# Attention values in rounded high and low parts, split by VectorE and GpSimd; scan operands copied to PSUM; MLP scales made in the scan

## The chip, the cores and the metric

One core of one Trainium2 chip runs the kernel. The metric is the device time of one execution in microseconds (us), lower is better. Engines are named as in the profile: PE is TensorE (PEld its weight loads), DVE is VectorE, ACT is ScalarE, POOL is GpSimd, SP is SyncE, whose queue issues the DMAs.

## What is computed

Two layers over 2048 rows of 128 columns. Each layer adds a normalised attention-like part and then a normalised feed-forward part to the residual x:

```python
x = x + _layernorm(_L0_attn_ref(_layernorm(x), ...))   # 32-head state-space scan, chunks of 128 rows
x = x + _layernorm(_L0_ffn_ref(_layernorm(x), ...))    # gated MLP with ternary weights and scales s1, s2, ...
x = x + _layernorm(_L1_attn_ref(_layernorm(x), ...))   # causal attention, one head
x = x + _layernorm(_L1_ffn_ref(_layernorm(x), ...))    # 8 experts, routed
```

The MLP's first step is `silu(x w1 * s1) * (x w2 * s2)`. The attention, on which most of the change bears, is:

```python
Q, K, V = X @ Wq, X @ Wk, X @ Wv                       # 64, 64 and 128 columns
attn = softmax(where(causal, Q @ K.T, -inf) / sqrt(64))
return attn @ V
```

## The kernel before

A tile is 128 rows, so there are NT = 16 tiles. `project` and `decays` make the scan's inputs, `scan` runs the chunks, then come `mlp`, `attention` and `experts`. Every stage is a block in which each engine has its own program, written out in order; engines wait for each other only by semaphores. `p.after(engine, name, c)` waits until step c has counted `name`, and `p.link` lets an engine wait for its own instruction. Nothing is reordered by a scheduler: what the code of an engine says is its order.

**Scan** (lines 619 to 897). Per tile, DVE masks the scores (L805), scales the heads for five levels with scales that ACT has copied to PSUM (L659, `scale_bank`), decays the state (L845: state times `p.cd`, both in SBUF), adds to it (L851), gates the tile before (L825: terms times `p.sz`, both in SBUF) and takes the terms from PSUM (L833, L859). POOL scales four levels (L659) and sums the terms (L650 to L654). PE multiplies (L732, L738, L747, L753, L767, L772). After tile 9 (`HALF_DONE`) DVE has extra work for the statistics of the first half: `mixer_eps` (L905), `layer_variance` and `layer_factors`.

**MLP start** (lines 909 to 1222). SP loads h1, then the scales s1, s2 of both layers and s3, then h2 and w3. ACT rounds the weights to fp32r (L1058) and POOL subtracts to get the low parts (L1127). Before the first gating, DVE waits for all the scales and makes `half_s1` and `s12` (L1196, L1197); ACT waits for these before its first tanh (L1072). Each of four blocks of the first product needs tanh on ACT, three DVE instructions (L1161, L1164, L1169) and a subtraction on POOL (L1114); PE's block m waits for the gating of block m - 2.

**Attention.** The projection loop has, per tile, on DVE: normalise (L268), copy the values out of PSUM (L1369), and two subtractions (L1371, L1372). Then a pass over the scores finds each row's maximum. The last block makes the product with the values. Its 40 steps are pairs of a group g of four query tiles and a key tile kb, 1 to 4 tiles wide: 28 steps have the full width of 512 and each group ends in four diagonal steps of width 512, 384, 256 and 128, each of which finishes one tile. The order of PE is: scores of step n + 2, then the values' product of step n. The probabilities of a step are written by ACT:

```python
nc.scalar.activation(probs[:, n % 4, t0 * P:F], banks[n % 4][:, t0 * P:F], ACT.Exp, scale=DQ ** -0.5)
ins = nc.tensor.matmul(sums[j][:, 0:D + 1], probs[:, n % 4, j * P:(j + 1) * P], val[:, kb, :], ...)
```

Both operands are f32, so PE runs each of these products as two passes (two weight loads and two matmuls of 129 columns in the trace). DVE only empties a finished tile (L1477, L1478, L1480). In group 2 it also makes the statistics of the layer's first half with ACT's square root (`layer_stats` at (2,0), `layer_root` at (2,2), `layer_scaled` at (2,3) to (2,6)), POOL adds the result to x (`layer_added(g, 4)`, its only work here), and at (2,11) DVE takes the statistics of the new x (`row_stats`, `x_stats`), for which ACT takes another square root at (3,2).

## Time and profile before

| | us |
|---|---|
| median of 3 runs | 690.86 (688.17 to 691.82) |
| profiled execution, whole time | 688.4 |
| its span | 686.4 |
| scan, tiles on PE | about 91 to 277 |
| MLP | about 279 to 432 |
| attention: projection, maxima, values | about 432 to 466, 467 to 495, 495 to 548 |
| experts | about 549 to 686 |

Each row of a group of lines gives line, engine, operation, output<-inputs, shapes and count, then busy time and mean ns of one, then the idle time of the engine just before these instructions and what ended it. A timeline row begins with start and duration in us; x2 or more means that consecutive instructions of one kind were merged, and [a <-b] is idle time of the engine that b ended. An engine that is idle while another one sets the pace costs nothing.

### The profile page before, as it was taken

The page shows a single profiled execution, that of the slowest core. Times are in us where ns is not written, and L with a number is a line of the kernel's source. Part 1 is how long each engine was busy: PE and PEld are TensorE (multiplying, and loading weights), DVE is VectorE, ACT ScalarE, POOL GpSimd, SP SyncE. Part 2 cuts the span into 40 slices and gives each one's busy share as a digit, 9 for nine tenths or more (in the row PEclk, how much of TensorE's full clock was granted, in tenths as well). Part 3 has the DMA queues.
Part 4 walks back from the last instruction along what each step waited for, and adds up shares of the span by engine and source line. Part 5 has one row for each costly group of instructions (what it writes and reads, how often), then busy time and mean ns, then how long its engine had stood idle before and what let it go on. Part 6 is the DMA issues. An engine that isn't in the chain of part 4 may idle for free. (4 is left out here: it accounts for less than half of the span.)

```text
span 686.4 us, 8664 instructions
## 1 busy us (share of the span) xinstructions
PE 523.3 (76%) x2654; PEld 421.9 (61%) x2654; DVE 439.2 (64%) x1076; ACT 228.7 (33%) x544; POOL 273.2 (40%) x268
## 2 busy tenths in 40 slices
PE   4957519999998997468999999478699853079860
PEld 2633217788887785346888888367598842068850
DVE  4549986999999995675344340689532175057647
ACT  2783400111212221364224433340257441034443
POOL 0005741787886785254141621220002014714433
PEclk9987858999999998589999999779799955579995
DMA  7000010000000000500000000650000010111123
GB/s 238 1 0 0 0 38 1 2 0 1 1 1 0 1 1 0 154 1 0 1 1 0 0 0 0 251 93 1 0 1 1 1 33 8 54 40 54 55 66 95
DMA packets 21699, 20.53 MB, mean 30 GB/s; under 512 B 4512, under 2 KB 18976, under 8 KB 21280
## 3 DMA queue, kind: packets, MB, share of 16 engines
q1 hardware_dynamic: 20384, 17.49, 8.5%
q0 software_dynamic: 1280, 2.63, 1.2%
q8 instruction: 15, 0.25, 0.2%
q14 instruction: 20, 0.16, 0.1%
HBM read 14.85 MB, written 5.26 MB: 29 GB/s over the span
## 5 line engine op out<-in xcount | busy, mean ns | idle before, releaser
L767 PE MATMUL terms_psum<-x_scaled,scores 128*128 128x256 f32 x512 | 117.6, 384 | 1.0 <-DVE terms L859 1.0
L767 PEld LDWEIGHTS terms_psum<-x_scaled,scores 128*128 128x128 f32 x512 | 96.5, 193 | 13.5 <-issue 1.3
L659 POOL TENSOR_TENSOR x_scaled<-x_heads,source_scale 128x512 f32<-128x512 f32 x62 | 71.5, 1185 | 9.0 <-PEq L127 9.0
L246 POOL TENSOR_TENSOR x_res<-x_res,layer_out 128x128 f32<-128x128 f32 x48 | 21.8, 486 | 109.4 <-ACT layer_out L239 109.3
L1012 PE MATMUL hidden_psum<-hidden_high,mlp_weights_high 128*128 128x512 f32 x128 | 52.2, 408 | 6.1 <-ACT gelu_out L1083 2.4
L1012 PE MATMUL hidden_psum<-hidden_low,mlp_weights_high 128*128 128x512 f32 x128 | 51.2, 400 | 0.0
L1012 PE MATMUL hidden_psum<-hidden_high,mlp_weights_low 128*128 128x512 f32 x128 | 51.0, 399 | 0.0
L1814 ACT ACTIVATE expert_hidden<-slot_up_psum,slot_vecs 128x128 f32<-128x128 f32 x96 | 27.4, 367 | 63.2 <-PE slot_up_psum L1777 63.2
L659 DVE TENSOR_TENSOR x_scaled<-x_heads,scale_psum 128x512 f32<-128x512 f32 x75 | 46.0, 680 | 0.0
L650 POOL TENSOR_TENSOR terms<-terms 128x768 f32<-128x768 f32 x15 | 27.2, 1815 | 44.0 <-DVE terms L833 44.0
L1894 POOL DMA_INDIRECT routed<-slot_out,slot_token x24 | 23.7, 987 | 41.8 <-DVE slot_out L1854 41.8
L1114 POOL TENSOR_TENSOR hidden_low<-silu_product,hidden_high 128x512 fp32r<-128x512 f32 x16 | 20.6, 1286 | 47.9 <-DVE hidden_high L1169 47.9
L1466 PE MATMUL v_sum<-v_rows,probs 128*128 128x129 f32 x272 | 38.3, 283 | 0.9 <-ACT probs L1506 0.8
L833 DVE TENSOR_TENSOR terms<-terms_psum,target_scale 128x768 f32<-128x768 f32 (+1 forms) x32 | 34.6, 1081 | 6.7 <-PE terms_psum L772 6.7
L805 DVE TENSOR_TENSOR scores<-score_psum,level_mask 128x2048 f32<-128x2048 f32 x16 | 36.4, 2277 | 3.4 <-issue 3.4
L1466 PEld LDWEIGHTS v_sum<-v_rows,probs 128*128 128x128 f32 x272 | 35.8, 195 | 3.7 <-ACT probs L1506 1.7
L1842 DVE COPY slot_weights<-expert_w 128x512 f32 x24 | 10.6, 443 | 36.4 <-issue 36.4
L1012 PEld LDWEIGHTS hidden_psum<-hidden_high,mlp_weights_high 128*128 128x128 f32 x128 | 24.4, 191 | 14.4 <-ACT gelu_out L1083 3.7
L1777 PE MATMUL slot_up_psum<-slot_turned,slot_weights 128*128 128x128 f32 x192 | 28.9, 297 | 5.3 <-DVE slot_turned L1834 5.0
L1161 DVE SCALAR_TENSOR_TENSOR silu_part<-silu_part,w_psum 128x512 f32<-128x512 f32 x16 | 11.0, 685 | 34.1 <-ACT silu_part L1072 34.0
L1120 POOL TENSOR_TENSOR hidden_low<-gelu_out,hidden_high 128x512 fp32r<-128x512 f32 x16 | 21.2, 1324 | 27.1 <-DVE hidden_high L1179 27.0
L1477 DVE COPY layer_out<-v_sum 128x128 f32<-128x128 f32 x16 | 4.6, 290 | 41.9 <-PE v_sum L1466 41.9
(280 smaller groups left out, 1256.8 us busy)
## 6 DMA issues: line engine op xcount, KB each, us to landing
expert_w<-in_ew1T SPq DMA_DIRECT2D x1, 2048.0 KB, 8.8
expert_w<-in_ew2T SPq DMA_DIRECT2D x1, 2048.0 KB, 13.2
slots<-clear_slots SPq DMA_DIRECT2D x1, 1548.0 KB, 10.7
slot_rows<-slots SPq DMA_DIRECT2D x24, 64.5 KB, 1.8
x_res<-in_L_attn_x SPq DMA_DIRECT2D x4, 256.0 KB, 3.9
level_mask<-in_level_masks SPq DMA_DIRECT2D x1, 1024.0 KB, 10.6
mlp_late_weights<-in_h1T SPq DMA_DIRECT2D x1, 1024.0 KB, 5.3
mlp_late_weights<-in_h2T SPq DMA_DIRECT2D x1, 1024.0 KB, 7.5
```

The source lines that it names most:

```text
L246: self.nc.gpsimd.tensor_tensor(self.x[:, c, :], self.x[:, c, :], self.ao[:, c, :], ALU.add).then_inc(self.sem("x_added"), 1)
L650: engine.tensor_tensor(tm[:, k, 0:3, :], tm[:, k, 0:3, :], tm[:, k, 4:7, :], ALU.add).then_inc(S("b_half"), 1)
L659: return engine.tensor_tensor(heads(xs[:, k, level, :]), heads(p.xb[:, c, :]), e, ALU.mult)
L767: nc.tensor.matmul(p_terms[:, l, :], gm[:, k, j, r, :], xs[:, k, j, r * DI:(r + 1) * DI], start=(n == 0), stop=(n == len(parts) - 1))
L805: nc.vector.tensor_tensor(gm[:, k, :, :, :].rearrange("p l r m -> p l (r m)"), pg.unsqueeze(1).to_broadcast([P, LEV + 1, R * P]), p.gmask[ ...
L833: return nc.vector.tensor_tensor(tm[:, k, lo:hi, :].rearrange("p l (h q) -> p l h q", q=HD), p_terms[:, lo + 1:hi + 1, :].rearrange("p l ( ...
L1012: ins = nc.tensor.matmul(ph[:, m % 2, :], w_parts[wp][:, lo:lo + P], h[l][hp][:, kk, :], start=(kk == 0 and n == 0), stop=(kk == FB - 1 an ...
L1120: nc.gpsimd.tensor_tensor(h[1][1][:, m, :], gelu_out[:, m % 2, :], h[1][0][:, m, :], ALU.subtract).then_inc(S("d_gelu_low"), 1)
L1466: ins = nc.tensor.matmul(sums[j][:, 0:D + 1], probs[:, n % 4, j * P:(j + 1) * P], val[:, kb, :], start=(kb == 0), stop=(kb == TG * g + j))
L1777: ins = nc.tensor.matmul(ph[:, k, m * P:(m + 1) * P], weights[:, q % 4, 0, m * P:(m + 1) * P], xst[:, k, :], start=True, stop=True)
L1814: ins = nc.scalar.activation(hid[:, k, m * P:(m + 1) * P], ph[:, k, m * P:(m + 1) * P], ACT.Relu, bias=own[:, q, D + 2 + m:D + 3 + m])
L1894: g.indirect_dma_start(p.routed, bass.IndirectOffsetOnAxis(ap=tok[n % 2][:], axis=0), ys[:, n % 2, :], None).then_inc(S(f"returned{n % 2}" ...
```

## The change

**Values' product.** The values are kept as a rounded high part and a low remainder (`v_high_low`, fp32r, 130 columns each, the last two for the row sums). Of each step's probabilities DVE makes a rounded copy (`split`, L1508 of the new kernel) and POOL subtracts to get the low part (L1544). PE then runs, per key and query tile, a matmul of 260 columns with the high part and one of 130 columns with the low part, both fp32r. The probabilities' buffers are three instead of four, and ACT waits for POOL's subtraction of three steps before. The finished tile is emptied with a copy, a link and an addition in place of one copy. `layer_added(g, 4)` stands in the middle of POOL's loop, behind its step (3,1).

**Scan.** ACT copies the decays and silu(z) to PSUM beside the scales, and DVE's decay and gate read them there. **MLP.** The four scale vectors are loaded at the scan's start and `half_s1` and `s12` are made by DVE behind tile 9 of the scan; s3 has its own semaphore. **Semaphores.** SP clears the 21 semaphores of the first stages during the MLP, and later names use them again.

```diff
@@ scan
+            for j, name in enumerate(["w1_s", "w2_s", "h1_s", "h2_s"]):
+                p.load(sp, "scales_in", p.scales[:, j, :], p.i[name])
             p.load(sp, "w_out_in", wo[:], ...)
...
             def scales_out(c):
-                p.after(a, "b_scaled_dve", c - 1)
-                nc.scalar.activation(scale_bank, p.es[:, LEV + 2 - BY_DVE:LEV + 2, c, :], ACT.Copy).then_inc(S("b_scales_out"), 1)
+                if c == 1:
+                    p.after(a, "b_decayed", 0)
+                if c >= 2:
+                    p.after(a, "b_gated", c - 2)
+                if c < NT - 1:
+                    nc.scalar.activation(scale_bank, p.es[:, LEV + 2 - BY_DVE:LEV + 2, c + 1, :], ACT.Copy)
+                    ins = nc.scalar.activation(decay_bank, p.cd[:, c, :], ACT.Copy)
+                if c:
+                    ins = nc.scalar.activation(z_bank, p.sz[:, c - 1, :], ACT.Copy)
+                ins.then_inc(S("b_scales_out"), 1)
...
-                nc.vector.tensor_tensor(ys[:, k, :], tm[:, k, 0, :], p.sz[:, c, :], ALU.mult).then_inc(S("b_gated"), 1)
+                p.after(v, "b_scales_out", c + 1)
+                nc.vector.tensor_tensor(ys[:, k, :], tm[:, k, 0, :], z_bank, ALU.mult).then_inc(S("b_gated"), 1)
...
-                                            per_row(p.cd[:, c, :], HD), ALU.mult).then_inc(S("b_decayed"), 1)
+                                            per_row(decay_bank, HD), ALU.mult).then_inc(S("b_decayed"), 1)
...
+            v.wait_ge(S("scales_in"), 64)
+            p.link(v, nc.vector.tensor_scalar(p.half_s1[:], p.scales[:, 0, :], 0.5, None, ALU.mult), "dve_step")
+            nc.vector.tensor_tensor(p.s12[:], p.half_s1[:], p.scales[:, 1, :], ALU.mult).then_inc(S("silu_scales"), 1)
             mixer_eps(p, v, 0)
@@ mlp
             late(1, "h1")
-            for j, name in enumerate(["w1_s", "w2_s", "h1_s", "h2_s"]):
-                p.load(sp, "scales_in", scales[:, j, :], i[name])
-            p.load(sp, "scales_in", s3[:], ...)
+            p.load(sp, "w3_scale_in", s3[:], ...)
             late(2, "h2")
             late(2, "w3")
+            p.clear(sp, "a_", "b_")
...
-            a.wait_ge(S("silu_scales"), 1)
             tanh(0, range(FB))
...
-            v.wait_ge(S("scales_in"), 80)
-            p.link(v, nc.vector.tensor_scalar(half_s1[:], scales[:, 0, :], 0.5, None, ALU.mult), "dve_step")
-            nc.vector.tensor_tensor(s12[:], half_s1[:], scales[:, 1, :], ALU.mult).then_inc(S("silu_scales"), 1)
+            v.wait_ge(S("silu_scales"), 1)
             gated(0, range(FB))
@@ attention, projection
-                    nc.vector.tensor_copy(val[:, bass.ds(c, 1), 0:D].rearrange("p a d -> p (a d)"), pv[:, k, 0:D])
+                    p.link(v, nc.vector.tensor_copy(val[:, c, 0, 0:D], pv[:, k, 0:D]), "dve_step")
+                    nc.vector.tensor_tensor(val[:, c, 1, 0:D], pv[:, k, 0:D], val[:, c, 0, 0:D], ALU.subtract)
@@ attention, values
-                    t.wait_ge(S("exp_done"), n + 1)
+                    t.wait_ge(S("probs_split"), n + 1)
...
-                        ins = nc.tensor.matmul(sums[j][:, 0:D + 1], probs[:, n % 4, j * P:(j + 1) * P], val[:, kb, :],
-                                               start=(kb == 0), stop=(kb == TG * g + j))
+                        nc.tensor.matmul(sums[j][:, 0:2 * (D + 2)], ph[:, n % 3, j * P:(j + 1) * P], val[:, kb, :, :].rearrange("p a d -> p (a d)"),
+                                         start=(kb == 0), stop=False)
+                        ins = nc.tensor.matmul(sums[j][:, 0:D + 2], pl[:, n % 3, j * P:(j + 1) * P], val[:, kb, 0, :],
+                                               start=False, stop=(kb == TG * g + j))
...
+                def split(n):
+                    g, kb, t0 = steps[n]
+                    cols = slice(t0 * P, F)
+                    v.wait_ge(S("exp_done"), n + 1)
+                    if n >= 3:
+                        v.wait_ge(S("v_summed"), n - 2)
+                    nc.vector.tensor_copy(ph[:, n % 3, cols], probs[:, n % 3, cols]).then_inc(S("probs_high"), 1)
...
+                    if n + 2 < len(steps):
+                        split(n + 2)
...
+                        step(nc.vector.tensor_copy(p.ao[:, kb, :], sums[j][:, 0:D]))
+                        nc.vector.tensor_tensor(p.ao[:, kb, :], sums[j][:, D + 2:2 * D + 2], p.ao[:, kb, :], ALU.add)
...
-                p.layer_added(g, 4)
+                for n, (group, kb, t0) in enumerate(steps):
+                    cols = slice(t0 * P, F)
+                    g.wait_ge(S("probs_high"), n + 1)
+                    nc.gpsimd.tensor_tensor(pl[:, n % 3, cols], probs[:, n % 3, cols], ph[:, n % 3, cols], ALU.subtract).then_inc(S("probs_split"), 1)
+                    if (group, kb) == (3, 1):
+                        p.layer_added(g, 4)
...
-                    if n >= 4:
-                        a.wait_ge(S("v_summed"), n - 3)
+                    if n >= 3:
+                        a.wait_ge(S("probs_split"), n - 2)
```

The order on DVE at the end of group 2 of the values' product, where the statistics of x stand; before:

```order
L1480 BN_STATS layer_row_stats<-layer_out 128x6
L258 BN_STATS x_row_stats<-x_res 128x6 x8
L176 BN_AGGR x_moments<-x_row_stats 128x2 x8
L185 RECIPROCAL x_rstd<-x_rstd 128x8
L1477 COPY layer_out<-v_sum 128x128
```

and after:

```order
L1508 CAST probs_high<-probs 128x512
L1520 COPY layer_out<-v_sum 128x128
L1521 TENSOR_TENSOR layer_out<-v_sum,layer_out 128x128
L1522 COPY layer_eps<-v_sum 128x1
L1524 BN_STATS layer_row_stats<-layer_out 128x6
L267 BN_STATS x_row_stats<-x_res 128x6 x8
L185 BN_AGGR x_moments<-x_row_stats 128x2 x8
L194 RECIPROCAL x_rstd<-x_rstd 128x8
L1508 CAST probs_high<-probs 128x512 x11
```

The rounded copies of steps from (3,2) on now stand behind the statistics of x; the copy that stands first here is that of step (3,1).

The order on POOL in the block of the values' product, before (the only row in it) and after:

```order
L246 TENSOR_TENSOR x_res<-x_res,layer_out 128x128 x8
L1433 UNCONDITIONAL_BRANCH
L1697 UNCONDITIONAL_BRANCH
L246 TENSOR_TENSOR x_res<-x_res,layer_out 128x128 x8
L1703 TENSOR_TENSOR payload<-x,xhat_scale 128x16x128
```

```order
L1544 TENSOR_TENSOR probs_low<-probs,probs_high 128x128
L1544 TENSOR_TENSOR probs_low<-probs,probs_high 128x512 x2
L255 TENSOR_TENSOR x_res<-x_res,layer_out 128x128 x8
L1544 TENSOR_TENSOR probs_low<-probs,probs_high 128x512 x11
L1544 TENSOR_TENSOR probs_low<-probs,probs_high 128x384
```

The eight additions to x stand between the subtractions of steps (3,1) and (3,2).

The order on DVE in the scan behind tile 9; before:

```order
L829 BN_STATS layer_row_stats<-layer_out 128x6
L905 TENSOR_SCALAR layer_eps<-layer_eps 128x8
L176 BN_AGGR layer_moments<-layer_row_stats 128x2 x8
L179 TENSOR_TENSOR layer_moments<-layer_moments,layer_eps 128x8
L805 TENSOR_TENSOR scores<-score_psum,level_mask 128x2048
```

and after:

```order
L854 BN_STATS layer_row_stats<-layer_out 128x6
L894 TENSOR_SCALAR half_s<-hidden_scales 128x4
L895 TENSOR_TENSOR s_s_half<-half_s,hidden_scales 128x4
L934 TENSOR_SCALAR layer_eps<-layer_eps 128x8
L185 BN_AGGR layer_moments<-layer_row_stats 128x2 x8
L188 TENSOR_TENSOR layer_moments<-layer_moments,layer_eps 128x8
L829 TENSOR_TENSOR scores<-score_psum,level_mask 128x2048
```

Two instructions that stood at the MLP's start stand ahead of the statistics here.

## Rows read from the trace of the kernel before

**Rows 1.** The page, PE's busy tenths and TensorE clock in 40 slices of 17.2 us.
```profile
PE   4957519999998997468999999478699853079860
PEclk9987858999999998589999999779799955579995
```
**Rows 2.** Stretch of scan: us, PE, PEld, DVE, ACT, POOL busy, clock, DMA, GB/s.
```profile
164.06:204.57 40.52, 40.52 (x205) 33.23 (x204) 40.24 (x54) 7.38 (x24) 33.37 (x29) 1.00 0.00 1
```
**Rows 3.** Groups of instructions in the stretch from 164 to 205 us, PE and ACT.
```profile
L767 PE MATMUL terms_psum<-x_scaled,scores 128*128 128x256 f32 x129 | 29.3, 379 | 0.0
...
L675 ACT ACTIVATE scale_psum<-source_scale 128x160 f32<-128x160 f32 x4 | 1.2, 308 | 1.7 <-DVE x_scaled L659 1.7
```
**Rows 4.** Timeline of one scan tile on DVE, and the decay's durations, min/median/max.
```profile
172.68 1.11 DVE L845 TENSOR_TENSOR state_decayed<-state,chunk_decay 64x256 f32<-64x256 f32 x1
...
174.16 0.84 DVE L825 TENSOR_TENSOR y_gated<-terms,silu_z 128x256 f32<-128x256 f32 x1
...
L845 DVE TENSOR_TENSOR state_decayed<-state,chunk_decay x15: 407/1109/1301, 111.2 to 256.4; 64x256 f32<-64x256 f32 x15
```
**Rows 5.** Timeline behind tile 9 of the scan, DVE and POOL.
```profile
208.53 1.23 DVE L905 TENSOR_SCALAR layer_eps<-layer_eps 128x8 f32<-128x8 f32 x1 [0.47 <-DVE layer_row_stats L829]
...
207.93 1.80 POOL L650 TENSOR_TENSOR terms<-terms 128x768 f32<-128x768 f32 x1 [1.65 <-DVE terms L833]
```
**Rows 6.** Timeline of the MLP's start: POOL, DVE and PE.
```profile
286.37 4.52 POOL L1127 TENSOR_TENSOR mlp_weights_low<-mlp_late_weights,mlp_weights_high 128x2048 fp32r<-128x2048 f32 x1 [17.66 <-ACT mlp_weights_high L1058]
...
287.35 3.57 DVE L1196 TENSOR_SCALAR half_s<-hidden_scales 128x4 f32<-128x4 f32 x1 [3.06 <-DMA w_scale<-in_L_ffn_w_s]
...
293.85 0.80 PE L996 MATMUL w_psum<-mlp_xt_high,mlp_weights_high 128*128 128x512 f32 x1 [5.39 <-DVE hidden_high L1169]
```
**Rows 7.** Timeline in the MLP: copies on DVE and subtractions on POOL.
```profile
293.37 0.43 DVE L1169 CAST hidden_high<-silu_product 128x512 fp32r<-128x512 f32 x1
...
377.64 1.38 DVE L1179 CAST hidden_high<-gelu_out 128x512 fp32r<-128x512 f32 x1 [0.34 <-ACT gelu_out L1083]
...
377.44 1.29 POOL L1120 TENSOR_TENSOR hidden_low<-gelu_out,hidden_high 128x512 fp32r<-128x512 f32 x1 [5.57 <-DVE hidden_high L1179]
379.16 1.29 POOL L1120 TENSOR_TENSOR hidden_low<-gelu_out,hidden_high 128x512 fp32r<-128x512 f32 x1 [0.43 <-DVE hidden_high L1179]
```
**Rows 8.** Timeline of PE in the values' product, group 2 to group 3.
```profile
523.00 1.11 PE L1466 MATMUL v_sum<-v_rows,probs 128*128 128x129 f32 x8
...
524.01 0.27 PE L1450 MATMUL turned_bank<-q_high_max,k_low 128*128 128x128 f32 x1
524.12 0.27 PE L1453 MATMUL turned_bank<-unit_and_masks 128*128 128x128 f32 x1
...
527.00 1.05 PE L1466 MATMUL v_sum<-v_rows,probs 128*128 128x129 f32 x8
...
528.36 1.05 PE L1466 MATMUL v_sum<-v_rows,probs 128*128 128x129 f32 x8
```
**Rows 9.** Stretch from 495 to 547.6 us, columns as in rows 2; who waited for probs.
```profile
495.00:547.60 52.60, 51.20 (x368) 47.84 (x368) 13.37 (x74) 31.97 (x57) 3.47 (x8) 0.96 0.00 1
...
  PEld v_sum L1466: 1.7, 2
```
**Rows 10.** Statistics in the values' product: page's group of additions, timeline of ACT and DVE.
```profile
L246 POOL TENSOR_TENSOR x_res<-x_res,layer_out 128x128 f32<-128x128 f32 x48 | 21.8, 486 | 109.4 <-ACT layer_out L239 109.3
...
512.72 1.28 ACT L190 ACT_TABLE_LOAD   x1
...
515.53 0.60 ACT L1506 ACTIVATE probs<-turned_bank 128x512 f32<-128x512 f32 x1
...
529.14 0.64 DVE L176 BATCH_NORM_AGGREGATE x_moments<-x_row_stats 128x2 f32<-128x6 f32 x8
```
**Rows 11.** Timeline of DVE in the attention's projection loop.
```profile
460.14 0.29 DVE L1369 COPY v_rows<-v_psum 128x128 f32<-128x128 f32 x1
...
461.90 0.28 DVE L1371 TENSOR_TENSOR k_low<-qk_psum,k_high 64x128 fp32r<-64x128 f32 x1 [0.18 <-ACT k_high L1329]
```

More of the change, by code:

```diff
@@ L120, in sem, with clear @@
         if name not in self.sems:
-            self.sems[name] = self.ctx.enter_context(self.nc.semaphore(name))
+            self.sems[name] = self.cleared.pop() if self.cleared else self.ctx.enter_context(self.nc.semaphore(name))
         return self.sems[name]
+    def clear(self, eng, *prefixes):
+        done = [name for name in self.sems if name.startswith(prefixes)]
+        for name in done:
+            eng.sem_clear(self.sems[name])
+        self.clearing = [self.sems.pop(name) for name in done]
     def lead(self, eng, *names, n=LEAD):
@@ L293, in program @@
         p.mlp_up = p.sb(ctx, "mlp_up_weights", [P, 2 * F])
+        p.scales = p.sb(ctx, "hidden_scales", [P, 4, FB])
+        p.half_s1 = p.sb(ctx, "half_s1", [P, FB])
+        p.s12 = p.sb(ctx, "s1_s2_half", [P, FB])
         with ExitStack() as m:
@@ L920, in mlp @@
         w_parts = [sbr(f"mlp_weights_{part}", [P, columns["w3"]]) for part in ("high", "low")]
-        scales = p.sb(s, "hidden_scales", [P, 4, FB])
+        scales, half_s1, s12 = p.scales, p.half_s1, p.s12
         s3 = p.sb(s, "w3_scale", [P, D])
@@ L1277, in _ @@
                 nc.gpsimd.memset(cut[:], 0.0)
-                nc.gpsimd.memset(val[:, :, D:D + 1], 1.0)
+                nc.gpsimd.tensor_copy(val[:, :, 0, D:D + 2], p.ones[:, 0:1].unsqueeze(2).to_broadcast([P, NT, 2]))
+                nc.gpsimd.tensor_copy(val[:, :, 1, D:D + 2], p.mask_st[:, P - 1:P].unsqueeze(2).to_broadcast([P, NT, 2]))
                 p.link(g, nc.gpsimd.memset(p.clear[:, :, 0:D], 0.0), "pool_step")
@@ L1476, in _ @@
                         v.wait_ge(S("v_summed"), n + 1)
-                        nc.vector.tensor_copy(p.ao[:, kb, :], sums[j][:, 0:D])
+                        step = lambda ins: p.link(v, ins, "dve_step")
+                        step(nc.vector.tensor_copy(p.ao[:, kb, :], sums[j][:, 0:D]))
+                        nc.vector.tensor_tensor(p.ao[:, kb, :], sums[j][:, D + 2:2 * D + 2], p.ao[:, kb, :], ALU.add)
                         nc.vector.tensor_copy(den[:, kb:kb + 1], sums[j][:, D:D + 1]).then_inc(S("v_sums_out"), 1)
```

24 lines of the change are left out of this document (16 added, 8 removed).

## The prediction

> **What bounds the kernel now.** I read first the busy tenths and the clock in 40 slices [rows 1]: PE is at 9 in nearly all slices of the scan and of the values' product (the slices from 499 us on), so these two stages are PE's as long as nothing else is late. For the scan I then took the busy times of a stretch of four tiles [rows 2]: 40.52 us of 40.52 on PE, which is 10.13 a tile, and 40.24 on DVE; the groups of the same stretch [rows 3] give PE no idle time (0.0 ahead of the terms' matmuls). The reader is to see that both engines are full and that PE has not one gap for DVE. For the values' product the stretch of 52.6 us [rows 9] has PE at 51.20, DVE at 13.4 and POOL at 3.5, and PE's loads waited for probabilities 1.7 us in all. Its pace is 1.36 us a full step, from 527.00 to 528.36, and 4.00 for the four diagonal steps of a group, from 523.00 to 527.00 [rows 8]. Only the MLP's start has a plain hole: PE idle for 5.39 us until 293.85 [rows 6].
>
> **The scan.** The decay takes 1.11 us and the gate 0.84 [rows 4], against a least decay of 0.41 in the same row. The excess is a wait for POOL: both read two SBUF operands while POOL scales heads. With the second operand in PSUM I expect 0.41 for each, 1.13 a tile off DVE. PE has no gap in which that could be returned: its own work is 10.13 a tile, so the steady tiles give 0, and 0.4 in the second tile, where the decay was at its longest. ACT's copies (0.31 for the scales; two more, of fewer and of more columns) lie in ACT's idle time, 7.4 of 40.5 us being busy [rows 2, 3], and the wait that comes first there, for the gate of two tiles before, ends half a tile ahead of its need; if that cover were gone, each copy would cost up to 0.4 a tile. DVE gets two small instructions behind tile 9. The next one there, of 8 columns, lasted 1.23 us because POOL held on until 209.73 with a 1.80 us addition [rows 5]; the new ones take that wait over and then each risks another. Between 0.3 and 2.1, I take 1.0, near the middle, since the next POOL instruction starts about when the first one ends. Behind them are queued the statistics and all of tile 10's work, for which PE waits. Scan: **+0.6**. The four small loads ahead of W_out delay it by about 2 us at a point where its first use is over 10 us away: 0.
>
> **The MLP's start.** Before, DVE waited 3.06 us for the scales and then its 4-column instruction lasted 3.57 us, up to the end of POOL's 4.52 us subtraction (286.37 to 290.89) [rows 6]. Without these two, tanh can start when ACT's rounding ends, at 286.3. What is late next is the same POOL instruction: the third gating instruction, the copy L1169, is a copy in SBUF, of the kind that waited below, so PE's third block starts at 290.89 + 0.3, not at 293.85. **-2.7**, between 0 (the larger h2 load, now issued earlier, delays h1) and -4.5 (PE's clock recovers sooner). The 21 clears cost SP's queue time ahead of loads that are needed 100 us later: 0.
>
> **The projection of the attention.** Each tile's copy of the values (0.29 [rows 11]) becomes a rounding copy, a link and a subtraction of about 0.3: 0.33 more on DVE, 5.3 for 16 tiles if all of it shows. In every second tile DVE waited 0.18 for ACT just behind it [rows 11], and the first tiles wait for ACT's statistics anyway. **+2.8**, between 1 and 5.3.
>
> **The values' product.** PE's part does not shrink. Two f32 passes are replaced by one fp32r pass of 260 columns and one of 130. The fp32r passes of 128 columns start 0.11 us apart (524.01, 524.12 [rows 8]), and the f32 passes start 0.11 to 0.14 apart too (8 in 1.11): the weight load sets that, not the columns. So 4 x 2 x 0.11 stays.
>
> What is new is the chain behind the exponentials: DVE's rounding copy, 0.43 for 512 columns, and POOL's subtraction, 1.29 [rows 7]. They do not overlap. In the MLP the same pair of shapes met: a copy issued at 377.64 while POOL subtracted lasted 1.38 instead of 0.43 and ended 0.29 behind POOL, and POOL's next subtraction, which needed it, started at 379.16. From one POOL start to the next that is 379.16 - 377.44 = **1.72 us** for 1.29 of work, and here every step is such a pair. The Trainium skill, page "SBUF — State Buffer", section "Who interferes with whom", says the same: a copy in a 2-port mode and a GpSimd instruction share a port pair that is locked for a whole instruction; by that rule the pace is the measured 1.72, and without it 1.29 + 0.15 = 1.44.
>
> Could DVE round a step further ahead, so that only 1.29 + 0.3 counts? Its exponentials come from scores that PE issues behind the product of the step before the one POOL has in hand: 0.9 + 0.4 for PE and 0.6 for ACT (515.53 in rows 10) with hand-overs make some 2.2 us, longer than one POOL instruction, so the copy does not get ahead. I take 1.72.
>
> The sum: (a) the first product waits for copy, subtraction and two hand-overs: 0.43 + 1.29 + 0.2 = 1.9. (b) Of the 39 intervals between 40 steps 24 are of full width: 24 x (1.72 - 1.36) = 8.6. (c) Three turns between groups: the chain subtraction of 384 columns (about 1.0), product 0.7, scores 0.6, exponential 0.6, copy 0.6 with the output row ahead of it on DVE, subtraction 1.3 and hand-overs 0.5 is 5.4, against 4.0 now [rows 8]: 3 x 1.4 = 4.2. (d) Statistics. At (3,1) POOL does eight additions, 8 x 0.45 (21.8 / 48 [rows 10]) = 3.6, in front of the subtraction of (3,2); behind the last of them DVE still has a row statistic 0.3, the aggregate 0.64, ACT's root 0.3, a reciprocal 0.2, the copy 0.43 and hand-overs 0.4, where 0.43 is usual: +5.5. At (2,0) to (2,3) DVE's aggregate 0.64 and an addition of up to 0.6, ACT's root 0.4, its table load 1.28, the exponential 0.60 [rows 10] and the copy stand between two copies: 3.9 against 1.72, +2.2. Before, the two places cost at most the 1.7 of rows 9: together +6.0. (e) A hole of over 5 us in PE's work: in the MLP the clock row has a 5 and an 8 in the slices around such a hole, 274 to 309 us [rows 1]. At 1.2 GHz a full step takes PE 2 x 1.3 instead of 1.72: 1.5 for two steps, between 0 and 4. Together 22.2, so this stage ends near 75 us instead of 52.6.
>
> Total: 688.4 + 0.6 - 2.7 + 2.8 + 22.2 = 711.3 on the profiled execution, which lies 2.5 under the median of the three runs; on the median it is 713.8. I predict **713**.
>
> **The rivals.**
> - **Copy and subtraction side by side.** Then POOL's pace is 1.44: (b) falls to 24 x 0.08 = 1.9 and the total to about 704 to 706. For it: POOL lasted 1.29 while DVE read PSUM beside it. Against: the 1.38 us copy [rows 7], the 3.57 us instruction [rows 6]. 0.11.
> - **PE's clock falls to 1.2 GHz and stays.** PE is then idle a quarter of each step. Were half of the 30 steps behind the first group at 2.6 instead of 1.72: +13, 726. Against: in the slice from 463 us, the maxima, PE is not full either (8) and the clock reads 9 [rows 1]. 0.09.
> - **VectorE paces the scan, and the time ends lower.** If PE's back-to-back instructions hide waits for DVE, 1.13 x 14 tiles = 15.8 come off. With the whole cost of the attention the total is 698; it gets under 688 only if that cost is under 18, as in the first rival with its statistics half hidden: 685. The near equality of 40.24 and 40.52 speaks for it, the 0.0 of idle time against it [rows 2, 3]. 0.05 for 698, 0.04 for 685.
> - **PE's product gets shorter.** The Trainium skill, "TensorE: Matmul & The Clock Gate", section "Weight-path perf modes — Fast Weight Load (FWL) and DoubleRow", has weights of a type other than FP32 loaded faster; the fp32r loads of rows 8 do not show it. As a mechanism here: passes of 130 columns at 0.055 would save 136 x 0.055 = 7.5 on PE, but POOL's 1.72 covers PE's step anyway, and only turns and start return some 1: 712. 0.03, inside the forecast's range.
>
> **How the numbers follow.** Forecast 713 with 0.68 (own range 705 to 723), the rivals as given. To leave out no more than 2 in 10 the range goes from 702 to 724. This kernel's runs tell about 0.5% (3.5 us) from no change. Slower by over 0.5%: forecast, side by side, clock, the short product and 698: 0.91 after taking off a little for what I have not thought of. Within: 0.04. Faster: 0.05.
>
> **What would show it.** In the profile after: POOL's subtractions start 1.7 us apart in full steps and rounding copies last 1.3 to 1.5 instead of 0.43; PE's product waits for POOL; a hole of some 6 us in group 3; the stage from first score to last product near 75 us. In the scan tiles stay 10.13 apart though decay and gate last 0.41. In the MLP, PE's hole shrinks from 5.4 to about 2.8. The forecast is wrong if the subtractions come 1.4 apart, or if the scan's tiles get shorter.

## The result, and the profile after

The changed kernel takes 712.94 us (median, 710.40 to 714.31), the kernel before 691.34 us in the same comparison: a ratio of 1.0316 with a 95% interval of 1.0269 to 1.0364, 21.6 us slower. The profiled execution took 714.31 us, its span is 712.5 us. The forecast was 713 us (711.3 for a profiled execution). Between the two profiled executions (688.4 and 714.31) it is 25.9 us, where 22.9 were forecast.

Where the 26.1 us between the two spans lie, by the same marks in both traces:

| stretch | before | after | difference | forecast |
|---|---|---|---|---|
| to the scan's first terms | 106.5 | 106.9 | +0.4 | 0 |
| scan, first terms to last terms | 163.7 | 164.9 | +1.2 | +0.6 |
| MLP, from there to the last hidden product | 156.0 | 151.4 | -4.6 | -2.7 |
| from there to the first scores of the values' product | 68.8 | 72.2 | +3.4 | +2.8 |
| values' product | 52.1 | 75.5 | +23.4 | +22.2 |
| the rest (experts) | 139.4 | 141.7 | +2.3 | 0 |

The last row is no part of the change: in the eleven other profiles of this study that stretch is 139.9 to 141.9 us, whatever the kernel. The profile of before has the shortest; the clock reads 0.50 for some 58 us of it, and for some 61 us after. The values' product of before began at the low clock too: it reads 0.50 until 499.5 us, which makes the 0.96 of [rows 9].

**Values' product.** The page's rows of PE and of its clock, then the stretch of the whole stage (columns: stretch, PE, PEld, DVE, ACT and POOL busy with counts, clock, DMA share, GB/s), which answers to [rows 9], with the four scan tiles of [rows 2] under it:

```profile
PE   4957439999998994788999995785986944068860
PEclk9987759999998997799999996798889955569995
```

```profile
495.20:571.00 75.80, 62.69 (x368) 54.57 (x368) 44.76 (x127) 32.25 (x57) 48.16 (x48) 0.86 0.00 1
164.66:205.17 40.51, 40.51 (x206) 33.20 (x205) 35.82 (x52) 8.75 (x33) 31.80 (x29) 1.00 0.00 1
```

PE makes the same number of passes (368), but the stage lasts 75.8 us instead of 52.6, POOL is busy for 48.2 us of it instead of 3.5, and the clock reads 0.86. The timeline of the full steps near the end, POOL and DVE, shows the pace:

```profile
561.05 1.28 POOL L1544 TENSOR_TENSOR probs_low<-probs,probs_high 128x512 fp32r<-128x512 f32 x1 [0.36 <-DVE probs_high L1508]
562.70 1.29 POOL L1544 TENSOR_TENSOR probs_low<-probs,probs_high 128x512 fp32r<-128x512 f32 x1 [0.37 <-DVE probs_high L1508]
```

```profile
561.44 1.18 DVE L1508 CAST probs_high<-probs 128x512 fp32r<-128x512 f32 x1 [0.47 <-ACT probs L1555]
563.08 1.19 DVE L1508 CAST probs_high<-probs 128x512 fp32r<-128x512 f32 x1 [0.46 <-ACT probs L1555]
```

The copy issued at 561.44 runs until 562.62, 0.29 behind POOL's end at 562.33, and POOL's next subtraction starts 0.08 behind it. So a step is 1.29 + 0.28 + 0.08 = 1.65 us. A copy of 512 columns that meets no subtraction takes 0.43. Of the stage's 40 copies 22 were issued while POOL subtracted, and all of these ended 0.15 to 0.35 us behind POOL's end. Two more came a moment ahead of a subtraction: they took no longer than alone, and POOL's two subtractions, started at 497.74 and 549.47, lasted 1.35 and 1.51 instead of 1.29. By the rule of the Trainium skill ("SBUF — State Buffer", "Who interferes with whom") whoever issues first holds the shared ports for its whole instruction: the trace agrees on who waits, 22 times for the copy and twice for POOL.

The hole of group 3, in the timelines of POOL, DVE, ACT and PE:

```profile
541.07 1.29 POOL L1544 TENSOR_TENSOR probs_low<-probs,probs_high 128x512 fp32r<-128x512 f32 x1 [0.37 <-DVE probs_high L1508]
542.31 3.35 POOL L255 TENSOR_TENSOR x_res<-x_res,layer_out 128x128 f32<-128x128 f32 x8
547.84 1.26 POOL L1544 TENSOR_TENSOR probs_low<-probs,probs_high 128x512 fp32r<-128x512 f32 x1 [2.18 <-DVE probs_high L1508]
```

```profile
542.87 3.11 DVE L267 BATCH_NORM_STATS2 x_row_stats<-x_res 128x6 f32<-128x128 f32 x8 [0.97 <-POOL x_res L255]
546.02 0.64 DVE L185 BATCH_NORM_AGGREGATE x_moments<-x_row_stats 128x2 f32<-128x6 f32 x8
546.70 0.30 ACT L199 ACTIVATE x_rstd<-x_moments,act_bias 128x8 f32<-128x8 f32 x1 [4.87 <-DVE x_moments L185]
...
547.27 0.43 DVE L1508 CAST probs_high<-probs 128x512 fp32r<-128x512 f32 x1
```

```profile
549.16 0.58 PE L1494 MATMUL v_sum<-v_high_low,probs_high 128*128 128x260 f32 x1 [5.10 <-POOL probs_low L1544]
```

From one subtraction to the next 6.77 us pass (541.07 to 547.84). Behind the hole PE runs at 1.2 GHz (0.50), and then at 2.4 again:

```profile
549.00:555.00 6.00, 5.84 (x23) 5.46 (x24) 1.24 (x3) 1.28 (x3) 4.12 (x4) 0.50 0.00 0
555.00:566.00 11.00, 10.95 (x73) 9.37 (x73) 5.98 (x7) 4.22 (x8) 7.71 (x7) 0.97 0.00 1
```

**Scan.** The decay lasts 0.41 in all 15 tiles, and DVE's busy time of [rows 2] fell from 40.24 to 35.82, while four tiles on PE still take 40.51:

```profile
L871 DVE TENSOR_TENSOR state_decayed<-state,scale_psum x15: 402/405/407, 111.6 to 260.0; 64x256 f32<-64x256 f32 x15
```

Behind tile 9 (timelines of DVE, POOL and PE, as [rows 5]):

```profile
208.56 1.79 DVE L894 TENSOR_SCALAR half_s<-hidden_scales 128x4 f32<-128x4 f32 x1
210.39 0.16 DVE L895 TENSOR_TENSOR s_s_half<-half_s,hidden_scales 128x4 f32<-128x4 f32 x1
210.47 1.25 DVE L934 TENSOR_SCALAR layer_eps<-layer_eps 128x8 f32<-128x8 f32 x1
```

```profile
208.53 1.81 POOL L664 TENSOR_TENSOR terms<-terms 128x768 f32<-128x768 f32 x1 [2.02 <-DVE terms L858]
```

```profile
218.73 1.19 PE L756 MATMUL score_psum<-bc_turned 64*128 64x128 f32 x4 [2.74 <-DVE state L877]
```

DVE waits twice for the end of a POOL instruction instead of once. PE's idle time before this matmul is 2.74 us now, and it was 1.81 in the kernel before:

```profile
217.21 0.68 PE L732 MATMUL score_psum<-bc_turned 64*128 64x128 f32 x4 [1.81 <-DVE state L851]
```

**MLP's start** (POOL, DVE, PE; answers to [rows 6]):

```profile
287.92 4.54 POOL L1152 TENSOR_TENSOR mlp_weights_low<-mlp_late_weights,mlp_weights_high 128x2048 fp32r<-128x2048 f32 x1 [16.06 <-ACT mlp_weights_high L1084]
```

```profile
290.23 2.51 DVE L1194 CAST hidden_high<-silu_product 128x512 fp32r<-128x512 f32 x1
```

```profile
292.79 0.77 PE L1022 MATMUL w_psum<-mlp_xt_high,mlp_weights_high 128*128 128x512 f32 x1 [2.76 <-DVE hidden_high L1194]
```

**Projection.** DVE's tiles follow each other 1.52 us apart at full clock, 3.05 a pair (timeline of DVE):

```profile
456.88 0.29 DVE L1396 CAST v_high_low<-v_psum 128x128 fp32r<-128x128 f32 x1
457.20 0.29 DVE L1397 TENSOR_TENSOR v_high_low<-v_psum,v_high_low 128x128 fp32r<-128x128 f32 x1
...
458.40 0.29 DVE L1396 CAST v_high_low<-v_psum 128x128 fp32r<-128x128 f32 x1
```

In the kernel before a pair took 2.75:

```profile
458.67 0.29 DVE L1369 COPY v_rows<-v_psum 128x128 f32<-128x128 f32 x1
...
461.42 0.29 DVE L1369 COPY v_rows<-v_psum 128x128 f32<-128x128 f32 x1
```

### The profile page after: what moved, and what is told of

Read it like the earlier page. It is cut to its first block and busy times, and to the rows that moved or that the text cites. A ratio compares the mean times of both kernels' runs of the same rounds, so it can differ in the third digit from the quotient of the medians.

```text
span 712.5 us, 8898 instructions
## 1 busy us (share of the span) xinstructions
PE 538.1 (76%) x2654; PEld 432.2 (61%) x2654; DVE 463.0 (65%) x1148; ACT 235.0 (33%) x575; POOL 313.1 (44%) x309
## 5 line engine op out<-in xcount | busy, mean ns | idle before, releaser
L673 POOL TENSOR_TENSOR x_scaled<-x_heads,source_scale 128x512 f32<-128x512 f32 x62 | 66.9, 1109 | 8.3 <-PEq L136 8.3
L1544 POOL TENSOR_TENSOR probs_low<-probs,probs_high 128x512 fp32r<-128x512 f32 (+3 forms) x40 | 44.9, 1124 | 57.4 <-DVE probs_high L1508 57.4
L1494 PE MATMUL v_sum<-v_high_low,probs_high 128*128 128x260 f32 x136 | 42.2, 379 | 12.8 <-POOL probs_low L1544 12.5
L1508 DVE CAST probs_high<-probs 128x512 fp32r<-128x512 f32 (+3 forms) x40 | 27.6, 693 | 29.3 <-ACT probs L1555 28.8
L1494 PEld LDWEIGHTS v_sum<-v_high_low,probs_high 128*128 128x128 f32 x136 | 29.8, 219 | 19.8 <-POOL probs_low L1544 18.6
```

The costliest lines, as they stand in the source:

```text
L673: return engine.tensor_tensor(heads(xs[:, k, level, :]), heads(p.xb[:, c, :]), e, ALU.mult)
L1494: nc.tensor.matmul(sums[j][:, 0:2 * (D + 2)], ph[:, n % 3, j * P:(j + 1) * P], val[:, kb, :, :].rearrange("p a d -> p (a d)"), start=(kb = ...
L1508: nc.vector.tensor_copy(ph[:, n % 3, cols], probs[:, n % 3, cols]).then_inc(S("probs_high"), 1)
L1544: nc.gpsimd.tensor_tensor(pl[:, n % 3, cols], probs[:, n % 3, cols], ph[:, n % 3, cols], ALU.subtract).then_inc(S("probs_split"), 1)
```

## The experiments

### The parts alone: attention undone, MLP scales, PSUM copies

**e1_no_attention** is the changed kernel with the attention's part of the diff undone (the values' tile, the projection, and the loops of PE, DVE, POOL and ACT in the values' product).

> The changed kernel with the kernel before's projection loop and values' product; the scan's PSUM copies and the moved MLP scales stay. Theory (the loss is all in the attention; scan and MLP together give a little): the two traces put the scan at +1.2 us (a longer hole behind tile 9, some of it given back at the end) and the MLP at -4.7 us, so 3 to 4 us faster than before, 687 to 688. The values' product takes 52 us again. Rival (part of the loss comes from what the earlier stages leave behind, such as the clock at entry to the attention): less than 1 us faster than before, 690 to 691, and the values' product over 54 us.

Measured: 685.82 us, ratio to before 0.9925 (0.9897 to 0.9953), 3 to 7 us faster. So the attention costs 1.0316 - 0.9925 = 0.039 of 690, 27 us by the medians, and the rest of the change gives about 5 us. The two traces say the same: from e1 to the changed kernel the projection's stretch grows by 2.6 us and the values' product by 25.0. The values' product is back at 50.7 us, here at full clock:

```profile
489.90:540.60 50.70, 49.11 (x368) 45.92 (x368) 12.70 (x71) 31.28 (x57) 3.46 (x8) 1.00 0.00 1
```

The gain was expected at 3 to 4 us; the interval leaves that open and puts the rival (less than 1 us) out.

**e2_scales_only** is the kernel before with the hunks of the MLP scales and of the semaphores alone.

> The kernel before with the MLP's scales loaded and made in the scan alone; decay and gate read SBUF as before. Theory (the two small DVE instructions behind tile 9 lengthen PE's hole there from 1.8 us to some 2.7 us, after which the granted clock reads 0.5 for some 7 us, which costs about 2 us more; the MLP's start gives back 4.7): -1 to -4 us against before. In the trace the first small instruction lasts over 1.2 us and PE's hole there is over 2.5 us. Rival (the PSUM copies made the hole, by delaying ACT or DVE): the hole behind tile 9 stays at 1.8 us, no drop of the clock there, and the whole is 5 us faster.

Measured: 684.89 us, ratio 0.9907 (0.9877 to 0.9937). The hole behind tile 9 is there, with the low clock behind it (0.50 from 219 to 224 us), so the small instructions make it and not the PSUM copies; the gain, 4.4 to 8.5 us, is above the 1 to 4 us given. PE's timeline:

```profile
218.59 1.19 PE L747 MATMUL score_psum<-bc_turned 64*128 64x128 f32 x4 [2.74 <-DVE state L866]
```

**e3_psum_only** is the kernel before with the scan's PSUM copies alone.

> The kernel before with the decays and silu(z) copied to PSUM alone. Theory (PE has no gap to return, its tiles are its own work): the steady tiles stay 10.13 us apart although decay and gate fall to 0.41 us, the total is within 1 us of before; at most 1.5 us comes off at the two places where DVE is late, behind tile 9 and in the last two tiles. Rival (VectorE paces the scan): 1.13 us a tile comes off, 10 us or more in all.

Measured: 688.94 us against 691.51, ratio 0.9974 (0.9951 to 0.9997). VectorE does not pace the scan: four tiles take 40.50 us with DVE at 35.82. The gain of 0.2 to 3.4 us need not be the copies': six of the twelve runs took 686.9 to 687.7 us at a mean clock of 0.877 to 0.881, the other six 690.2 to 692.4 us at 0.870 to 0.874, so 4 us between runs of this one kernel go with the clock. The copies are looked at again under e11_quarters_no_psum.

```profile
163.40:203.90 40.50, 40.50 (x206) 33.19 (x205) 35.82 (x52) 8.74 (x33) 31.79 (x29) 1.00 0.00 1
```

### What paces the values' product

**e4_vector_alone**

```diff
-                    nc.vector.tensor_copy(ph[:, n % 3, cols], probs[:, n % 3, cols]).then_inc(S("probs_high"), 1)
+                    p.link(v, nc.vector.tensor_copy(ph[:, n % 3, cols], probs[:, n % 3, cols]), "dve_step")
+                    nc.vector.tensor_tensor(pl[:, n % 3, cols], probs[:, n % 3, cols], ph[:, n % 3, cols], ALU.subtract).then_inc(S("probs_split"), 1)
...
-                for n, (group, kb, t0) in enumerate(steps):
...
+                p.layer_added(g, 4)
```

> The changed kernel, but VectorE makes both the rounded copy and the subtraction of every step, with a link between them; GpSimd has only the eight additions, at the place they had before the change. Theory (the pace of 1.65 us is GpSimd's 1.28 us subtraction and VectorE's copy, which cannot run side by side): with both on VectorE a step costs it 0.43 + 0.1 + 0.69 = 1.2 us, under PE's 1.36, so full steps come 1.36 us apart, the long hole of group 3 goes, and the whole takes about 700 us (697 to 704). Rival (the pace is the length of the chain from scores over exponential and split to product, whichever engine does the split): full steps stay over 1.55 us apart and the total over 706.

Measured: 705.60 us (702.94 to 706.83), ratio 1.0236 (1.0212 to 1.0261), against 1.0316 for the changed kernel. Full steps come 1.38 us apart with PE busy all the time, so the split's arrangement set the 1.65. The chain of a step is shorter here too (0.43 + 0.69 against 0.43 + 1.29), so the rival is settled by the next run only. DVE's timeline, then the stretch:

```profile
554.10 0.43 DVE L1508 CAST probs_high<-probs 128x512 fp32r<-128x512 f32 x1 [0.25 <-ACT probs L1551]
554.57 0.69 DVE L1509 TENSOR_TENSOR probs_low<-probs,probs_high 128x512 fp32r<-128x512 f32 x1
555.49 0.43 DVE L1508 CAST probs_high<-probs 128x512 fp32r<-128x512 f32 x1 [0.23 <-ACT probs L1551]
```

```profile
549.00:562.00 13.00, 13.00 (x101) 12.43 (x100) 10.10 (x22) 5.41 (x11) 0.00 (x0) 1.00 0.01 2
```

The total is above its range of 697 to 704. The long hole of group 3 did not go but shrank: from PE's step (3,1) to (3,2) it is 3.65 us, against 6.72 in the changed kernel. And a new wait stands at each turn between groups: DVE splits steps ahead of emptying the finished tiles, and PE waits for the last of these. The last two intervals of a turn take 1.37 + 3.38 us instead of the 1.73 + 1.67 of the changed kernel; the three turns together cost 3.4 us more. The wait at the turn to group 3:

```profile
540.00 0.39 PE L1494 MATMUL v_sum<-v_high_low,probs_high 128*128 128x260 f32 x1 [1.53 <-DVE layer_eps L1523]
```

**e6_scalar_rounds** drops VectorE's `split`; ScalarE writes the rounded part with a second exponential.

```diff
-                    g.wait_ge(S("probs_high"), n + 1)
+                    g.wait_ge(S("exp_done"), n + 1)
...
                     if n >= 3:
-                        a.wait_ge(S("probs_split"), n - 2)
+                        a.wait_ge(S("v_summed"), n - 2)
+                    nc.scalar.activation(ph[:, n % 3, t0 * P:F], banks[n % 4][:, t0 * P:F], ACT.Exp, scale=DQ ** -0.5)
```

> The changed kernel without VectorE's rounded copies: ScalarE takes a second exponential of the same scores and writes it rounded; GpSimd subtracts as in the changed kernel, with its additions behind (3,1). Theory (the copy that has to wait for GpSimd's subtraction sets the pace): subtractions of 1.28 us follow each other 1.33 to 1.40 us apart in full steps though the chain of a step is no shorter (0.60 us of ScalarE in place of 0.43 of VectorE); the holes at the statistics stay or grow by ScalarE's extra 0.6 us, so 706 to 711 in all. Rival (the pace is the length of the chain): steps stay 1.65 us apart or more, 713 or more.

Measured: 705.72 us (703.95 to 708.50), just under its range of 706 to 711, ratio 1.0261 (1.0232 to 1.0290). GpSimd still subtracts at 1.28 us each, now 1.39 us apart in full steps with PE the bound, although each exponential is followed by a second one. ScalarE's exponentials keep their 0.60 us beside GpSimd's subtractions, and these their 1.28:

```profile
555.10 2.67 POOL L1532 TENSOR_TENSOR probs_low<-probs,probs_high 128x512 fp32r<-128x512 f32 x2 [0.15 <-ACT probs L1544]
```

Together with e4: GpSimd's subtraction by itself would not pace the stage, and a chain that is as long neither. It is the copy that must wait for its end.

**e7_x_stats_late**

```diff
                     if (g, kb) == (2, TG * (g + 1) - 1):
-                        p.row_stats(v, 4)
-                        p.x_stats(v, 6)
+                        pass
+                    if (g, kb) == (3, 6):
+                        p.row_stats(v, 4)
+                        p.x_variance(v, 6)
+                    if (g, kb) == (3, 9):
+                        p.x_root_inverse(v, 6)
...
-                    if (g, kb) == (3, 2):
+                    if (g, kb) == (3, 9):
```

> The changed kernel with the statistics of x in the values' product taken later by VectorE (row statistics and aggregate behind step (3,6), reciprocal behind (3,9), ScalarE's root behind its exponential (3,9)); GpSimd's eight additions stay behind (3,1). Theory (the hole of 6.8 us in group 3 is GpSimd's eight additions, 3.6 us, and behind them VectorE's statistics): the hole shrinks to about 5.2 us between two subtractions (3.6 + 1.65), and the root costs a hole of its own of up to 1.5 us later; if the shorter hole keeps the clock at 1.0 another 2.4 us come off: 1 to 4 us faster than the changed kernel, 709 to 712. Rival (the hole belongs to ScalarE's table load and root, not to the additions): the hole moves to step (3,9) at full size and the total stays at 713.

Measured: 710.58 us (708.83 to 711.60), ratio 1.0287 (1.0251 to 1.0323). From the subtraction before the additions to the one behind them it is 542.25 - 536.97 = 5.28 us, as expected, 1.5 less than 6.77:

```profile
536.97 1.27 POOL L1548 TENSOR_TENSOR probs_low<-probs,probs_high 128x512 fp32r<-128x512 f32 x1 [0.36 <-DVE probs_high L1508]
538.20 3.97 POOL L255 TENSOR_TENSOR x_res<-x_res,layer_out 128x128 f32<-128x128 f32 x8
542.25 3.73 POOL L1548 TENSOR_TENSOR probs_low<-probs,probs_high 128x512 fp32r<-128x512 f32 x3
```

The root took its own place later (two intervals of 2.52 and 2.66 instead of 1.65). The clock fell behind this hole too, for some 3 us instead of 7.

**e5_vector_alone_130** is e4_vector_alone without the low part of the values:

```diff
-                        nc.tensor.matmul(sums[j][:, 0:2 * (D + 2)], ph[:, n % 3, j * P:(j + 1) * P], val[:, kb, :, :].rearrange("p a d -> p (a d)"),
+                        nc.tensor.matmul(sums[j][:, 0:D + 2], ph[:, n % 3, j * P:(j + 1) * P], val[:, kb, 0, :],
```

> As e4_vector_alone, with the low part of the values left out of the product: the matmul of 260 columns becomes one of 130 (the addition that empties a tile becomes a maximum over the same columns). Theory (a pass of 128 weight columns costs PE about 0.11 us however few columns it multiplies): full steps and the total within 1 us of e4_vector_alone. Rival (the 260 columns cost PE about 0.11 us at 2.4 GHz by themselves, and 130 would cost 0.055): PE's step gets up to 0.2 us shorter and the total 2 to 7 us lower than e4_vector_alone.

Measured: 727.54 us (723.70 to 731.84), ratio 1.0586. Less work, and 22 us slower than e4: theory and rival both missed the total. The pace at full clock is what the first one said. Stretches of the same steps of group 1, e4_vector_alone and then this kernel, both 50 matmuls in 6.00 us:

```profile
509.00:515.00 6.00, 6.00 (x50) 5.83 (x49) 5.13 (x15) 1.98 (x5) 0.00 (x0) 1.00 0.01 3
```

```profile
508.00:514.00 6.00, 6.00 (x50) 5.82 (x49) 5.18 (x15) 2.10 (x5) 0.00 (x0) 1.00 0.01 3
525.00:543.00 18.00, 18.00 (x76) 17.22 (x76) 10.10 (x24) 5.51 (x12) 3.97 (x6) 0.50 0.00 1
552.00:580.00 28.00, 28.00 (x116) 26.45 (x115) 13.64 (x29) 6.76 (x12) 0.00 (x0) 0.50 0.00 1
```

Interval by interval, this kernel's full steps in group 1 are 1.36 and 1.25 us, as those of the kernel before (1.36 and 1.24), and those of e4 1.38 and 1.27: halving the columns of the wide pass saves 0.02 us a step. But behind each statistics hole the clock stayed at 0.50 for 20 us and more, with PE busy all the time: steps of 2.56 us. Its two passes are of 130 columns each. That alone doesn't keep the clock down: in group 0 of the same profile it reads 0.50 from 497 to 504 us and then 1.00, under the same passes.

**e12_hole_before** asks whether that belongs to narrow passes as such. The kernel before, with a hole made by ScalarE:

```diff
+                    exp = lambda: nc.scalar.activation(probs[:, n % 4, t0 * P:F], banks[n % 4][:, t0 * P:F], ACT.Exp, scale=DQ ** -0.5)
+                    for again in range(10 if (g, kb) == (3, 3) else 0):
+                        p.link(a, exp(), "act_step")
```

> The kernel before, with ScalarE repeating the exponential of step (3,3) ten times, each linked to the next (some 6.3 us), so that PE gets one hole of 5 to 6 us in group 3. It asks how the granted clock comes back when PE runs the kernel before's f32 passes of 129 columns. Theory 1 (every pattern of the values' product brings the clock back within some 7 us, as in the changed kernel): the whole is the hole plus 3 us, 697 to 701. Theory 2 (narrow passes keep the clock at 0.5, as in e5_vector_alone_130, where PE was busy all the time at 0.5 for 20 us and more): the steps behind the hole stay 2.5 to 2.6 us apart to the end of the stage, and the whole is 705 to 710.

Measured: 698.74 us (two runs, 697.47 and 700.01), ratio 1.0128 (1.0086 to 1.0170): theory 1. PE's hole is 7.14 us, and the clock is back after some 6 us:

```profile
539.71 2.09 PE L1466 MATMUL v_sum<-v_rows,probs 128*128 128x129 f32 x8 [7.14 <-ACT probs L1506]
```

```profile
539.40:546.00 6.60, 6.29 (x29) 5.93 (x29) 0.00 (x0) 2.42 (x5) 0.00 (x0) 0.55 0.00 0
546.00:557.00 11.00, 11.00 (x90) 10.59 (x89) 0.90 (x5) 4.82 (x9) 0.00 (x0) 1.00 0.00 1
```

The intervals behind the hole are 1.28 + 1.21 + 0.16 = 2.7 us longer than those of the kernel before; that is the price of one drop of the clock here. So f32 passes of 129 columns do get the clock back. Why the fp32r passes of 130 columns in e5 did not is left open.

### The two holes of PE ahead of the attention

**e8_scales_by_pool** and **e10_weights_in_quarters** start from e1_no_attention. Both have the first edit, e10 the second too:

```diff
-            v.wait_ge(S("scales_in"), 64)
-            p.link(v, nc.vector.tensor_scalar(p.half_s1[:], p.scales[:, 0, :], 0.5, None, ALU.mult), "dve_step")
-            nc.vector.tensor_tensor(p.s12[:], p.half_s1[:], p.scales[:, 1, :], ALU.mult).then_inc(S("silu_scales"), 1)
...
+                if c == 3:
+                    g.wait_ge(S("scales_in"), 64)
+                    p.link(g, nc.gpsimd.tensor_scalar(p.half_s1[:], p.scales[:, 0, :], 0.5, None, ALU.mult), "pool_step")
+                    nc.gpsimd.tensor_tensor(p.s12[:], p.half_s1[:], p.scales[:, 1, :], ALU.mult).then_inc(S("silu_scales"), 1)
```

```diff
-            nc.gpsimd.tensor_tensor(w_parts[1][:, lo:hi], uncut[1], w_parts[0][:, lo:hi], ALU.subtract).then_inc(S("hidden_weights_low"), 1)
+            for j in range(4):
+                q = slice(j * (hi - lo) // 4, (j + 1) * (hi - lo) // 4)
+                ins = nc.gpsimd.tensor_tensor(w_parts[1][:, lo:hi][:, q], uncut[1][:, q], w_parts[0][:, lo:hi][:, q], ALU.subtract)
+            ins.then_inc(S("hidden_weights_low"), 1)
```

> e1_no_attention with two edits: half_s1 and s12 are made by GpSimd within the scan's tile 3 instead of VectorE behind tile 9, and GpSimd's low part of the h1 weights (4.54 us) is made in four pieces of 512 columns. Theory (both holes of PE are VectorE waiting for the end of one GpSimd instruction): behind tile 9 PE's hole is back at 1.8 us with no drop of the clock (2 to 3 us less than e1_no_attention where its clock fell), and at the MLP's start the rounded copy of the first gating lasts at most 1.6 us instead of 2.51, so PE's hole is 1.8 us or less instead of 2.8: 682 to 685 in all. Rival (the copy waits for all of GpSimd's queue, as its pieces follow without a gap): the copy lasts 2.5 us or more and the MLP's start gains nothing.

> e1_no_attention with half_s1 and s12 made by GpSimd within the scan's tile 3 instead of VectorE behind tile 9; the h1 weights' low part is one GpSimd instruction of 4.54 us again. Theory: PE's hole behind tile 9 is 1.8 us as in e10_weights_in_quarters, and the MLP (first product of the hidden layer to the last) takes 151.4 us from the scan's end as in e1_no_attention, against 147.7 in e10_weights_in_quarters: 3 to 4 us slower than e10_weights_in_quarters, 684 to 687. Rival (the gain of e10_weights_in_quarters came from the scales): within 1 us of it.

e10 takes 681.87 us, ratio 0.9898 (0.9880 to 0.9916), at the lower edge of the 682 to 685 expected. VectorE slips in between the quarters: its copy lasts 0.43 instead of 2.51, GpSimd's four pieces 5.21 us instead of 4.54, and PE's hole of 2.76 is two of 0.50 and 1.01 (timelines of POOL, DVE and PE):

```profile
286.95 5.21 POOL L1156 TENSOR_TENSOR mlp_weights_low<-mlp_late_weights,mlp_weights_high 128x512 fp32r<-128x512 f32 x4 [16.02 <-ACT mlp_weights_high L1085]
```

```profile
289.34 0.43 DVE L1199 CAST hidden_high<-silu_product 128x512 fp32r<-128x512 f32 x1
```

```profile
217.33 1.19 PE L756 MATMUL score_psum<-bc_turned 64*128 64x128 f32 x4 [1.82 <-DVE state L877]
...
289.82 0.50 PE L1023 MATMUL w_psum<-mlp_xt_high,mlp_weights_high 128*128 128x512 f32 x1 [0.50 <-DVE hidden_high L1199]
292.50 0.50 PE L1023 MATMUL w_psum<-mlp_xt_high,mlp_weights_high 128*128 128x512 f32 x1 [1.01 <-DVE hidden_high L1199]
```

The hole behind tile 9 is back at 1.82 us, but against the expectation the clock fell behind it all the same (0.50 from 218 to 224 us). e8 takes 682.12 us, ratio 0.9902 (0.9866 to 0.9938), equal to e10, against the expected 3 to 4 us more. In the traces the expected difference is there and something else offsets it: from the scan's last terms to the last hidden product e8 needs 153.7 us and e10 147.7, while the scan took e8 160.9 us and e10 164.5, since e8's clock stayed up behind tile 9. Not all of the 6.0 is the quarters': e8 was expected at the 151.4 of e1, whose difference to e10 is 3.7. The medians hide that e8's runs lie apart: four at a mean clock of 0.878 to 0.880 took 681.0 to 683.1 us, two at 0.869 and 0.870 took 687.0 and 685.5. e10 has one run at 0.880 with 679.9, and five at 0.873 with 681.0 to 682.5. So at either mean clock e10 is the lower, by 1 to 3 us and by some 4 us, on few runs; the medians alone do not show the stage's gain.

**e11_quarters_no_psum** is e10 without the scan's PSUM copies.

> e10_weights_in_quarters without the scan's PSUM copies (decay and gate read SBUF as before the change). Theory (the copies return nothing in the steady tiles and some 2 us at the two ends where VectorE is late): 1 to 3 us slower than e10_weights_in_quarters, 683 to 686 if that stands at 682. Rival (the copies are worth nothing at all, and what e3_psum_only showed was the clock): equal within 1 us, 681 to 683.

Measured: 681.69 us (680.02 to 683.89), ratio 0.9882 (0.9855 to 0.9908): no different from e10, so the rival holds here. With e3's 0.9974 beside it the copies are worth between nothing and 3 us; a nearer value isn't settled. e8, e10 and e11 lie 7 to 8 us below the kernel before in runs beside it, and so beat both kernels.

## Why the prediction was right, and where it was not

The total (713, measured 712.9), its sign and the mechanism behind most of it were right. Of its terms several were off, and these errors nearly cancel: that the total is met within 0.1 us is luck.

- **GpSimd and VectorE do not split side by side: right, with its size off.** Forecast 1.72 us a step, measured 1.65: the 1.72 was read from a single pair, whose hand-over took longer than the 0.08 us here. Step (b) priced 24 full intervals at +0.36 each. In the 15 of them that neither statistics nor the clock disturbed the stage lost 3.4 us, not 5.4: at the pace it is 0.29 instead of 0.36, and where PE caught up behind a stretch at the low clock its intervals are 1.38 to 1.41, hardly longer than before. That the two do not overlap is shown by the 22 copies that ended behind a subtraction, and that this sets the pace by e4 (1.38) and e6 (1.39).
- **PE's part does not shrink: right.** PE's own full step is 1.38 with the wide pass and 1.36 with two narrow ones (e4, e5), against 1.36 before. The fp32r loads last 0.188 us in the median, the f32 ones of the kernel before 0.192. By the rule of the Trainium skill ("TensorE: Matmul & The Clock Gate", "Weight-path perf modes — Fast Weight Load (FWL) and DoubleRow") weights of a type other than FP32 load faster. No run here shows it.
- **Statistics (d): right in size.** The subtractions' intervals at (2,2) and (2,3) are 1.85 and 4.00, and 6.77 at (3,2): 7.7 us above the pace, less the 1.7 of before, is 6.0 against +6.0. e7 confirms the split of the long one: 5.28 for the additions, the rest VectorE's statistics.
- **Clock (e): mis-sized.** Forecast 1.5 for one drop. There were two, behind (2,3) and behind (3,2), 2.1 and 2.3 us above the pace. A third fell in group 0, where PE waited 2.2 us for the first split: at 1.2 GHz the first three intervals of that group are 1.6 us longer than before. Together 6.0. What was mis-sized is the count of holes and of the steps behind each (two steps at 2.6, where three were slow). e12 measures the price of one drop at 2.7 us.
- **Start and turns (a, c):** 1.2 for the start against 1.9. The three turns cost 3.2 against 4.2, and the end of group 3, which had no term, 0.8. With the group 0 of above and 16.6 for the 24 full intervals (b, d and e, forecast 16.1) this is the stage's 23.4.
- **Projection:** +2.8 forecast. From the last hidden product to the first scores the five profiles with the split take 72.1 us in the mean, the eight without 69.5: +2.6. Its working (0.33 a tile, of which part is hidden) reads 0.15 a tile in the trace.
- **Scan:** the 1.0 for the two small instructions is the 0.93 by which PE's hole grew. That the steady tiles return nothing is shown by the changed kernel and by e3. Not foreseen was the clock behind this hole. With a hole of 2.74 us it fell in five of seven profiles, with one of 1.8 us in two of six. Among the six profiles with 2.74 us and the PSUM copies the scan took 0.6 to 2.6 us more where it fell. In the profile of before it had fallen elsewhere, at 260 us, which may be why the difference of the two is only 1.2.
- **MLP's start: mis-sized.** -2.7 was taken between 0 and -4.5, and -4.6 came. PE's hole did shrink from 5.39 to 2.76, as worked out. The end that was set aside, that the clock recovers sooner, came on top: it is at 0.50 for some 4 us behind the hole instead of 7.

In sum the attention was undervalued (25.0 forecast, 27 by e1) and so was the gain of the rest (-2.1 forecast, -3 to -7 by e1), in opposite directions. Of the rivals, side by side, VectorE as the scan's bound and the shorter product are out; the clock that stays down did not happen in this kernel, but in e5 it did, for the price of 22 us, so its chance was not for nothing.

## What to carry to other kernels

Before work is split between VectorE and GpSimd, count a step as the sum of GpSimd's instruction and what is left of VectorE's behind it, if both work in SBUF: the gain can then be negative where each engine alone would be fast enough. Long GpSimd instructions on a path that VectorE shares are better cut in pieces. And each hole of a few us in PE's work is to be priced with the clock behind it, here mostly 1 to 3 us each, and far more in e5.

## What the runs showed that was not expected

- PE can stay at 1.2 GHz while it is busy all the time: 28 us with PE at 28.00 busy and the clock at 0.50 in e5, at matmuls of 130 fp32r columns. The same order of passes with one of 260 columns (e4), the f32 passes of 129 columns (e12) and e5's own group 0 had the clock back within some 7 us. What decides it is open.
- The same hole of PE doesn't always bring the clock down. Of seven profiles with 2.74 us behind tile 9, two stayed at 1.00 (e5, e7), and of six with 1.8 us two fell (e10, e12).
- One VectorE kind is free of GpSimd: eight row statistics ran at 0.29 us each (0.28 in the kernel before, with no addition beside them) among GpSimd's eight additions (542.87 in the hole above), each waiting only for its own addition.
